# Silu with one double-width softplus, exponentials in four SBUF tiles and the dtu product in PSUM, in a scan block with mixture-of-experts layers around it

### What is the reference?

```python
def _L0_attn_ref(x, ...):
    residual = x
    out = _rmsnorm(x, norm_w)
    x_branch, z_branch = jnp.split(out @ in_proj_w.T, 2, axis=-1)      # 256 each
    xp = jnp.pad(x_branch, ((0, 0), (D_CONV - 1, 0), (0, 0)))
    x_conv = conv_b
    for k in range(D_CONV):                                             # 4 taps
        x_conv = x_conv + xp[:, k:k + L, :] * conv_w[:, k]
    x_conv = _silu(x_conv)
    x_dbl = x_conv @ x_proj_w.T                                         # 16 + 16 + 16
    dt_low, B_ssm, C_ssm = ...
    dt = jax.nn.softplus(dt_low @ dt_proj_w.T + dt_proj_b)
    A = -jnp.exp(A_log)
    # h = exp(dt * A) * h + dt * u * B;  y = sum over 16 states of h * C, + u * D
    y = _selective_scan(x_conv, dt, A, B_ssm, C_ssm, D)
    y = y * _silu(z_branch)
    return _rmsnorm(y @ out_proj_w.T + residual, norm_f_w)

def _L0_ffn_ref(x, ...):        # 8 experts of which 2 count, and a shared one
    w = sigmoid of the two largest logits, normalised to sum 1
    hidden = jnp.square(jax.nn.relu(jnp.einsum('nd,ehd->neh', xf, w1)))
    moe_out = jnp.einsum('ned,ne->nd', jnp.einsum('neh,edh->ned', hidden, w2), we)
    return moe_out + square(relu(x @ cfc.T)) @ cproj.T

x = x + 0.5 * _L0_ffn_ref(_layernorm(x), ...)
x = x + _L0_attn_ref(_layernorm(x), ...)
x = x + 0.5 * _L0_ffn_ref(_layernorm(x), ...)
```

### What was edited?

Both halves of x and z go into one tile of four halves, and one Silu instruction of ScalarE makes u and the gate of z; the z matmuls move to slots 15 and 16 and into the accumulator `pAcc`. Softplus is now max(x, 0) plus a product of exp(-|x|) and a polynomial in ln(1 + exp(-|x|)), without a branch; exponential, logarithm, two squares and two operations of VectorE each take both halves (1,024 columns). The exponentials of the scan go to four SBUF tiles, two slots ahead. The product of dtu and B stays in PSUM, in place, and is made in the slot of its own scan. The steps of the side work are laid out anew over the slots, and the expert weights of x are broadcast pair by pair as the last experts release them.

```diff
+xz = sb("xz", [P, 2 * HV, L])
+uz = [sb(f"uz{p}", [P, 2 * HV, L]) for p in range(2)]
-cr = [sb(f"cr{h}", [P, L]) for h in range(HV)]
+ab = sb("ab", [P, HV, L])
+rl = sb("rl", [P, HV, L])
+lg = sb("lg", [P, HV, L])
+dt_ = sb("dt", [P, HV, L])
-bS = [sb(f"bS{i}", [P, L]) for i in range(4)]
+aS = [sb(f"aS{i}", [P, L]) for i in range(4)]
...
-X_FIN = 12
-X_E = (3, 4, 5, 6, 7, 8, 9, 10, 11)
-X_D = (4, 6, 6, 8, 8, 9, 10, 11, 12)
-Y_LN, Y_NORM, Y_XM, Y_T = 12, 13, 14, 15
-Y_TAP = ((16, 16, 17, 17), (18, 19, 19, 19))
-Y_SIG, Y_U, Y_XP = (17, 19), (19, 20), 21
-Y_DT, Y_LG, Y_SP, Y_MIN, Y_SPLIT = (21, 23), (22, 24), (23, 24), (24, 27), (25, 28)
-Y_B, Y_C, Y_Z, Y_ZS, Y_SZ = 25, 26, (27, 28), (28, 30), (29, 31)
+UX_MM, UX_FIN, UY_T, UY_XZ, UY_DTL, UY_DT, UY_B, UY_C = 0, 9, 10, 11, 13, 14, 16, 17
+X_FIN = 11
+X_E = (0, 1, 2, 4, 5, 6, 7, 8, 9)
+X_D = (1, 2, 4, 5, 6, 7, 8, 9, 10)
+Y_LN, Y_NORM, Y_XM, Y_T = 11, 12, 13, 14
+Y_TAP = ((15, 15, 16, 16), (17, 17, 18, 18))
+Y_Z, Y_SILU, Y_XP = (15, 16), 18, 20
+Y_DT, Y_EX, Y_LG, Y_TM, Y_HI = (21, 22), 23, 24, 26, 27
+Y_DT2, Y_DTU, Y_SPLIT = (26, 26), (27, 28), (28, 29)
+Y_B, Y_C = 24, 25
...
-W_E = (19, 20, 22, 23, 24, 25, 26, 27, 28)
-W_D = (20, 22, 23, 24, 25, 26, 27, 28, 30)
-G_LN, G_NORM, G_T, G_GATE, G_BIAS, G_SWT = 4, 5, 7, 8, 8, 29
+W_E = (19, 21, 22, 23, 25, 26, 27, 28, 29)
+W_D = (20, 22, 23, 24, 26, 27, 28, 29, 30)
+G_LN, G_NORM, G_T, G_GATE, G_BIAS, G_SWT = 4, 5, 7, 8, 8, 15
 GATE, TOP, TOP_SQRT, TOP_END = 10, 11, 13, 14
 Y0_SLOT, SUM_LAG = 19, 5
+A_PE, A_ACT = 2, 2
...
     def side(n, p, parts):
         if "w" in parts:
-            spread_weights("w", n - 1)
+            store_weights("w", n - 1)
+            sp.wait_ge(w_stored["w"], n * 16)
+            for i in range(E // 2):
+                broadcast_weights("w", i)
+        if "g" in parts:
+            store_weights("x", n + 2)
         if not isinstance(n, int) or -2 < n < NB - 3:
             sp.wait_ge(x1_ok, n + 2)
             load_x(n + 3, 1 - p)
-        if "x" in parts:
-            stack(0, n + 1)
         if "g" in parts:
-            spread_weights("x", n + 2)
+            sp.wait_ge(w_stored["x"], n * 16 + 48)
+        for i in range(E // 2):
+            if i == E // 2 - 1 and "x" in parts:
+                stack(0, n + 1)
+            if "g" in parts:
+                if "w" in parts:
+                    sp.wait_ge(t_ok["w"], (n - 1) * E + 2 * i + 2)
+                broadcast_weights("x", i)
...
     def replicate_dt(n, k):
         h, s, q = selected(k)
-        g = n * NT + k
-        if later(g - 1):
-            pe.wait_ge(h_ok, g - 1)
-        pe.matmul(pA[k % 2][:], rep_sel[:, s, :], stk[0][h][:, q, :], start=True, stop=True).then_inc(dtrep_ok, 1)
-    def replicate_dtu(n, k):
-        h, s, q = selected(k)
         if k % (RG * CG) == 0:
             pe.wait_ge(stk_ok[h], n * 128 + 128)
         g = n * NT + k
         if later(g - 1):
-            pe.wait_ge(b_ok, g - 1)
+            pe.wait_ge(dA_ok, g - 1)
+        pe.matmul(pA[k % 2][:], rep_sel[:, s, :], stk[0][h][:, q, :], start=True, stop=True).then_inc(dtrep_ok, 1)
+    def replicate_dtu(n, k):
+        h, s, q = selected(k)
+        g = n * NT + k
+        if later(g - 1):
+            pe.wait_ge(h_ok, g - 1)
         pe.matmul(pU[k % 2][:], rep_sel[:, s, :], stk[1][h][:, q, :], start=True, stop=True).then_inc(durep_ok, 1)
...
         if "g" in parts and k == G_SWT:
             pe.wait_ge(sw_ok, n + 3)
             if "w" in parts:
-                pe.wait_ge(relu_ok["w"], mw + 1)
+                pe.wait_ge(swT_ok["w"], mw + 1)
             else:
                 pe.wait_ge(ex_ok["x"], mg + 1)
             weight_rows("x").then_inc(full["g"], 1)
...
+                if k == Y_Z[h]:
+                    if h == 0:
+                        pe.wait_ge(xmT_ok, m + 1)
+                    else:
+                        pe.wait_ge(zc_ok, m * HV + h)
+                    pe.matmul(pAcc[:], inzT[:, h * P:(h + 1) * P], xmT[:], start=True, stop=True).then_inc(zfull_ok, 1)
             if k == Y_XP:
-                pe.wait_ge(u_ok, m * HV + HV)
-                project((xc_ok, m * HV + HV), [xpT[:, h, :] for h in range(HV)],
-                        [u_[1 - p][h][:] for h in range(HV)])
+                pe.wait_ge(xz_ok, m * HV + HV)
+                project((silu_ok, m + 1), [xpT[:, h, :] for h in range(HV)], [u_[1 - p][h] for h in range(HV)])
...
     def iteration(n, p, parts):
         for k in range(NT):
             if k == 0 and isinstance(n, int) and n == 0:
-                replicate_dtu(n, 0)
-                replicate_dtu(n, 1)
-                replicate_dt(n, 0)
+                for first_k in range(A_PE):
+                    replicate_dt(n, first_k)
+                    if first_k == 0:
+                        replicate_dtu(n, 0)
             if k + 1 < NT:
-                replicate_dt(n, k + 1)
+                replicate_dtu(n, k + 1)
             elif more(n):
-                replicate_dt(n + 1, 0)
-            if k + 2 < NT:
-                replicate_dtu(n, k + 2)
+                replicate_dtu(n + 1, 0)
+            if k + A_PE < NT:
+                replicate_dt(n, k + A_PE)
             elif more(n):
-                replicate_dtu(n + 1, k + 2 - NT)
+                replicate_dt(n + 1, k + A_PE - NT)
...
     def dA(n, k):
-        act.wait_ge(dtrep_ok, n * NT + k + 1)
-        act.activation(pA[k % 2][:], pA[k % 2][:], ACT.Exp, scale=a_neg[:, k:k + 1]).then_inc(dA_ok, 1)
+        g = n * NT + k
+        act.wait_ge(dtrep_ok, g + 1)
+        if later(g - 3):
+            act.wait_ge(h_ok, g - 3)
+        act.activation(aS[k % 4][:], pA[k % 2][:], ACT.Exp, scale=a_neg[:, k:k + 1]).then_inc(dA_ok, 1)
...
                 if k == Y_TAP[h][TAPS - 1]:
-                    act.wait_ge(full["x"], use_x(m, UY_X + h) + 1)
-                    act.activation(xc[h][:], bank["x"][:], ACT.Identity, bias=conv_b[:, h:h + 1], scale=0.5).then_inc(xc_ok, 1)
-                if k == Y_SIG[h]:
-                    act.wait_ge(xc_ok, m * HV + h + 1)
-                    act.activation(th[h][:], xc[h][:], ACT.Tanh).then_inc(thu_ok, 1)
+                    act.wait_ge(full["x"], use_x(m, UY_XZ + h) + 1)
+                    act.activation(xz[:, h, :], bank["x"][:], ACT.Identity, bias=conv_b[:, h:h + 1]).then_inc(xz_ok, 1)
             for h in range(HV):
                 if k == Y_Z[h]:
-                    act.wait_ge(full["x"], use_x(m, UY_Z + h) + 1)
-                    act.activation(sz[1 - p][h][:], bank["x"][:], ACT.Copy, scale=0.5).then_inc(z_ok, 1)
-                if k == Y_ZS[h]:
-                    act.wait_ge(z_ok, m * HV + h + 1)
-                    act.wait_ge(pq_ok, m * HV + HV)
-                    act.activation(th[2 + h][:], sz[1 - p][h][:], ACT.Tanh).then_inc(thz_ok, 1)
+                    act.wait_ge(zfull_ok, m * HV + h + 1)
+                    act.activation(xz[:, HV + h, :], pAcc[:], ACT.Copy).then_inc(zc_ok, 1)
+            if k == Y_SILU:
+                act.wait_ge(xz_ok, m * HV + HV)
+                act.wait_ge(zc_ok, m * HV + HV)
+                if later(m - 1):
+                    for h in range(HV):
+                        act.wait_ge(yg_ok[h], m - 1)
+                act.activation(uz[1 - p][:], xz[:], ACT.Silu).then_inc(silu_ok, 1)
+                act.preload_act_table_set("natural_log_exp_and_others")
             if k == Y_XP:
-                act.preload_act_table_set("natural_log_exp_and_others")
                 act.wait_ge(full["x"], use_x(m, UY_DTL) + 1)
                 act.activation(dbl[:], bank["x"][0:XR, :], ACT.Copy).then_inc(dbl_ok, 1)
             if k == Y_B:
...
             for h in range(HV):
                 if k == Y_DT[h]:
                     act.wait_ge(full["x"], use_x(m, UY_DT + h) + 1)
-                    act.activation(ab[h][:], bank["x"][:], ACT.Abs, bias=dtb[:, h:h + 1]).then_inc(abs_ok, 1)
-                    act.activation(rl[h][:], bank["x"][:], ACT.Relu, bias=dtb[:, h:h + 1]).then_inc(rl_ok, 1)
-                    act.wait_ge(abs_ok, m * HV + h + 1)
-                    act.activation(ab[h][:], ab[h][:], ACT.Exp, scale=-1.0).then_inc(ex1_ok, 1)
-                if k == Y_LG[h]:
-                    act.wait_ge(ex1_ok, m * HV + h + 1)
-                    act.activation(dt_[h][:], ab[h][:], ACT.Ln, bias=1.0).then_inc(lu_ok, 1)
-                    act.activation(th[h][:], ab[h][:], ACT.Square, bias=l1p[:, 0:1]).then_inc(pu_ok, 1)
-                    if later(m):
-                        act.wait_ge(sz_ok, m * HV)
-                    act.activation(th[2 + h][:], ab[h][:], ACT.Identity, bias=l1p[:, 2:3], scale=L1P_1).then_inc(pz_ok, 1)
-                    act.wait_ge(pu_ok, m * HV + h + 1)
-                    act.activation(th[h][:], th[h][:], ACT.Square, bias=l1p[:, 1:2],
-                                   scale=L1P_4 ** 0.5).then_inc(pv_ok, 1)
+                    act.activation(ab[:, h, :], bank["x"][:], ACT.Abs, bias=dtb[:, h:h + 1]).then_inc(ab_ok, 1)
```

(145 more changed lines are left out.)

11 lines of the change are left out of this document (3 added, 8 removed).

### What does the profiler show before the change?

The page is one execution under the profiler, slowest core; times in us unless marked ns, Lnnn a source line. Parts: engine busy times, 40 slices in busy tenths (PEclk is TensorE's granted clock), DMA queues, the critical chain, the costliest instruction groups (busy, mean ns, idle before and its releaser), DMA issues. The chain is left out here.

```text
span 997.1 us, 9653 instructions
## 1 busy us (share of the span) xinstructions
PE 748.7 (75%) x2336; PEld 320.1 (32%) x2336; DVE 785.8 (79%) x1394; ACT 511.0 (51%) x961; POOL 485.7 (49%) x380
## 2 busy tenths in 40 slices
PE   1565786688698969968698859885997689758827
PEld 1221232234233423323333423332433333223312
DVE  0441787789989997979899997999799988998632
ACT  1226543755287536835386537753684358524312
POOL 0002643783359435944368435943496347745400
PEclk9987596769799979989899979998998989767858
DMA  4200600060204102240206011320214020302001
GB/s 133 96 12 0 169 1 11 0 170 0 77 21 138 43 1 96 51 131 0 96 0 179 1 55 41 117 64 1 85 43 137 0 86 19 76 0 86 12 27 68
DMA packets 32964, 58.39 MB, mean 59 GB/s; under 512 B 6064, under 2 KB 15504, under 8 KB 32912
## 3 DMA queue, kind: packets, MB, share of 16 engines
q1 hardware_dynamic: 31760, 56.15, 19.0%
q10 hardware_dynamic: 1152, 1.70, 0.5%
HBM read 38.70 MB, written 2.36 MB: 41 GB/s over the span
## 5 line engine op out<-in xcount | busy, mean ns | idle before, releaser
L1012 POOL TENSOR_TENSOR pS<-hS,Crep 128x512 f32<-128x512 f32 x256 | 333.9, 1309 | 347.4 <-DVE hS L763 346.6
L763 DVE TENSOR_TENSOR_SCAN hS<-pA,bS 128x512 f32<-128x512 f32 x256 | 309.6, 1210 | 21.4 <-ACT pA L563 20.8
L395 PE MATMUL pA<-stk,rep_sel 128*128 128x512 f32 x256 | 163.5, 640 | 120.3 <-DVE hS L763 120.2
L563 ACT ACTIVATE pA<-pA,a_neg 128x512 f32<-128x512 f32 x256 | 165.9, 651 | 88.7 <-PE pA L395 87.5
L755 DVE TENSOR_TENSOR bS<-pU,Brep 128x512 f32<-128x512 f32 x256 | 172.7, 675 | 25.9 <-PE pU L404 22.1
L599 ACT ACTIVATE hid<-tS 128x512 f32<-128x512 f32 x144 | 90.6, 629 | 138.4 <-DVE tS L872 131.3
L376 PE MATMUL pAcc<-hid,w2T 128*128 128x512 f32 x288 | 146.2, 599 | 1.0 <-ACT hid L599 1.0
L395 PEld LDWEIGHTS pA<-stk,rep_sel 128*128 128x128 f32 x256 | 54.3, 212 | 245.6 <-DVE hS L763 208.2
L404 PE MATMUL pU<-stk,rep_sel 128*128 128x512 f32 x256 | 115.1, 450 | 3.6 <-DMA stk<-lo 3.6
L372 PE MATMUL bank_x<-xnT_x,w1T 128*128 128x512 f32 x144 | 82.5, 656 | 7.4 <-DVE tS L872 6.6
L412 PE MATMUL pY<-pS,sum_sel 128*32 128x512 f32 x512 | 80.6, 706 | 3.5 <-POOL pS L1012 3.5
(11 more groups left out here) (149 smaller groups left out, 958.1 us busy)
## 6 DMA issues: line engine op xcount, KB each, us to landing
wbc<-w_dram_x SPq DMA_DIRECT2D x32, 512.0 KB, 5.5
wbc<-w_dram_w SPq DMA_DIRECT2D x32, 512.0 KB, 5.4
stk<-hi SPq DMA_DIRECT2D x64, 128.0 KB, 2.4
stk<-lo SPq DMA_DIRECT2D x64, 128.0 KB, 2.4
x_in<-in_x SPq DMA_DIRECT2D x8, 256.0 KB, 6.5
out<-x SPq DMA_DIRECT2D x8, 256.0 KB, 3.5
hS<-in_rep_sel ACTq DMA_DIRECT2D x2, 256.0 KB, 7.0
w1T<-in_w1T ACTq DMA_DIRECT2D x2, 256.0 KB, 8.4
```

The lines of the kernel that those rows point to most:

```text
L395: pe.matmul(pA[k % 2][:], rep_sel[:, s, :], stk[0][h][:, q, :], start=True, stop=True).then_inc(dtrep_ok, 1)
L563: act.activation(pA[k % 2][:], pA[k % 2][:], ACT.Exp, scale=a_neg[:, k:k + 1]).then_inc(dA_ok, 1)
L763: dve.tensor_tensor_scan(hS[k % 4][:], pA[k % 2][:], bS[k % 4][:], 0.0, ALU.mult, ALU.add).then_inc(h_ok, 1)
L1012: pool.tensor_tensor(pS[k % 8][:], hS[k % 4][:], Crep[p][:], ALU.mult).then_inc(p_ok, 1)
```

### What were the times without the change?

| | |
|---|---|
| time, median of 3 runs | 1003.53 us (1000.81 to 1007.12) |
| span of the profiled execution | 997.1 us |
| busy: TensorE, VectorE, ScalarE, GpSimd | 748.7, 785.8, 511.0, 485.7 us |
| first and last start of a scan | 111.1, 936.4 us |
| the 256 scans (L763) | 309.6 us, 1210 ns each; idle before them 21.4 us, 20.8 of it until ScalarE's exponential (L563) |
| the 256 products with B (L755) | 172.7 us, 675 ns each; idle before them 25.9 us |
| table loads of ScalarE | 33, 1283 ns each |

### What happened to the run time?

The kernel now needs 11.0% more time.

The changed kernel takes 1114.17 us (median of 4 runs, 1109.94 to 1117.22) beside 1002.47 us before: ratio 1.1104, 95% interval 1.1065 to 1.1143. It is 112 us slower, where 957 us was predicted.

What follows compares the result with a forecast made beforehand. The prediction took VectorE's busy time per block as the bound: 1003.5 us, less 45 of busy time, less 30 of idle time, plus 28 for dependent product-scan pairs, gives 957 us, range 928 to 990.

Steps and rivals of the forecast that it cites:

- VectorE sets the pace, so what counts is its busy time: While the scan runs: VectorE busy 93.52 of 103.00 us in one block, ahead of TensorE's 84.09, so its time counts.
- the forecast's 35: Softplus, u and sz finish on VectorE: 16 double-width operations at 2.2 us each, 35 us, replacing 79.6 us.
- the forecast's 45: VectorE over the run: 45 us less busy time, net of the removed half-width and added double-width operations.
- The 103.00 us that it took for one block: Profile window while the scan runs, taken as one block, with VectorE busy 93.52 us of it.
- ScalarE loses two of four table loads, off the path: ScalarE in each block: two of four table loads go, counted as off the path.
- The stacked copy comes later, some 6 us at each of seven borders: Block borders: low halves in slot 28, not 25, copy needed in 30; TensorE, then VectorE wait; over 1% slower given 0.09.
- 30 us of idle time saved: VectorE: 30 us saved from 39.9 idle before finishing operations and 20.8 of scan waits for ScalarE.
- The dependent pair costs 0.11 us more, 28 us in all: Product and scan of slot k, back to back on VectorE: 0.11 us more per pair, times 256, 28 us.
- The fear that without a stock of finished products every delay would reach VectorE: Slower case at block borders: products in PSUM leave no finished stock, so VectorE waits behind TensorE; over 1% slower, 0.09.
- 2.2 us for a wide operation: VectorE's double-width finishing operations: 2.2 us each, estimated from 949 to 1,625 ns at half the width.

Runs made afterwards that it cites:

- the scan's part alone: Kernel before, with only exponentials in four SBUF tiles two slots ahead and the product in place in PSUM in its scan's slot: 1014.55 us, ratio 1.012.

### Why was the prediction wrong?

The main cause: the new layout of the side work put two waits at the head of TensorE's in-order queue, once per block each: one of 4.8 us for a square that stands behind Silu and its table loads in ScalarE's queue, and one of 4.7 us for the stack's copies. With the stack's copies made independent of the softplus chain the kernel took 1069.8 instead of 1114.2 us (44 us less). With a plain copy in place of Silu and its two table loads it took 1082.3 us (32 us less). With both, and one expert's slot put back, it took 1022.5 us. These three edits together take 92 us off a kernel that had become 112 us slower. They leave out Silu, its table loads and the true values of half of dt and dtu, so 92 us is the size of the two waits with the work in front of them, not what a correct kernel would gain. Of the 112 us, the scan's part of the change, alone in the kernel before, cost 12.

- **"VectorE sets the pace, so what counts is its busy time": the step that failed.** VectorE did get less to do. The eight finishing operations per block, 79.6 us in the run, became 23.9 us (two of 1,024 columns each, 1,765 and 1,225 ns), better than the forecast's 35. Its busy time as a whole fell by 35.1 us and not by the forecast's 45, mainly because the scan's part alone adds 26.4 (785.8 to 812.2 us: product and scan no longer overlap). But its idle time grew by 153.4 us. VectorE was busy for 89 to 91% of a block (97.06 of 109.10 us in one) only as long as each result arrived before its turn; the prediction took that for a property of the kernel, where it was one of the layout. (The 103.00 us that it took for one block were a window cut short; the six full blocks between the first and the last took 106 to 110 us.)

The two operations in question, in the groups of the changed kernel:

```profile
L959 DVE SCALAR_TENSOR_TENSOR dt<-lg,dt 128x1024 f32<-128x1024 f32 x8 | 14.1, 1765 | 35.3 <-ACT dt L719 35.3
...
L961 DVE SCALAR_TENSOR_TENSOR dt<-dt,ab 128x1024 f32<-128x1024 f32 x8 | 9.8, 1225 | 0.3
```

- **"ScalarE loses two of four table loads, off the path": wrong, the other half of the failed step.** There are fewer loads (17 in the run instead of 33), but what is left is one piece of 4.5 us that nothing can enter: load 1.28, Silu over 2,048 columns 1.91, load 1.28. ScalarE is only 43% busy; that says nothing of who stands behind those 4.5 us. The square of the first expert does, TensorE waits 4.81 us for it and VectorE 7.48 us for TensorE. Before, the work was cut in halves: a load at 493.12 us, the first tanh at 494.42, then two exponentials of the scan and a square of an expert (498.13) before the second tanh at 499.37. The slot that takes 9.9 us now took 1.7. How much of this is the order of the queue was tried too: with only the second expert's step one slot earlier, as before the change, the kernel took 1104.2 us, 10 less.

- **"The stacked copy comes later, some 6 us at each of seven borders": the mechanism and size were right, its chance was not.** It was named as the strongest way to a slower kernel, at 1,030 us with other terms, and slower by over 1% was given 0.09. The last slot of a block grew from 4.3 to 10.2 us, and fell to 4.0 when the copies waited for nothing. The slots could be counted before the run: low halves made three slots later and needed in the same slot as before, eight copies issued one after the other over 5 us (586.4 to 591.4). That belonged in the sum.

- **"30 us of idle time saved": partly right for the scan, and lost elsewhere.** With the scan's part alone, VectorE's waits for the exponential fell from 20.8 to 0.6 us and those of the product for TensorE from 22.1 to 10.0, 32 us in all. In the full change the waits of the product for TensorE rose to 69.6 us instead.

- **"The dependent pair costs 0.11 us more, 28 us in all": too small.** It costs 0.18 us (0.78 from product to scan, against 0.60) in the 232 pairs that have nothing between them, some 42 us in all. The figure had been taken from operations on four columns. Less the 32 us of waits that go, that leaves 10; the scan's part alone made the kernel 12 us slower (1014.6 us). The fear that without a stock of finished products every delay would reach VectorE was not borne out: with the whole scan part put back, stock included, the changed kernel still took 1106.2 us.

- **TensorE's clock was not in the sum.** In one block the granted clock fell from 0.93 to 0.83. It is 1.00 ahead of the wait for Silu and 0.73 in the 10 us behind it, where two matmuls for the projection start 0.85 us apart and the tap matmuls of the same width, ahead of the wait, 0.43. This is a consequence of the waits: with the three edits the mean over the run is 0.861 again, against 0.819, and the four matmuls of the projection take 1.88 us there instead of 3.62. How many of the 112 us are slow matmuls and how many idle time was not measured apart. The Trainium skill, page "TensorE: Matmul & The Clock Gate", section "What's actually happening", gives 1.2 GHz as the clock of an idle or cold array and 2.4 GHz as the other level; the 0.85 against 0.43 us in this trace agree with the factor of two.

### What carries over to other kernels?

In a kernel where all engines walk one order of slots, cost a new layout by its hand-overs: for each long piece on a lightly used engine, list what stands behind it in that queue, which engine waits for that, and what stands behind the wait in turn. A busy share of 90% on one engine doesn't protect the others' work from coming onto the path. Merging four short pieces into one wide one saves loads and start-up costs but makes a block that nothing can pass; check it against the slack of the slot, and check each chain that ends in a copy by its last issue, not its first.

### What was not expected of the hardware?

- A product and the scan that reads it: 0.78 us from start to start, against 0.60 where the scan doesn't need it, though both follow each other on VectorE. A short operation that stands behind the same product and doesn't read it starts after 0.60 us too. The Trainium skill, page "VectorE: DVE Perf Modes", section "The DRAIN you can't avoid", has a chain of eight copies take the same time with a semaphore behind each as with one at the end. The runs here differ: waiting for the operation directly ahead costs 0.18 us, so the measurement decides.
- An operation of VectorE with both inputs in SBUF took longer when GpSimd was already at work as it started. The first of the two wide operations of softplus took 1.23 us in the start-up, with GpSimd idle, and 1.87 us where an operation of GpSimd was running when it started:

```profile
101.48 1.23 DVE L959 SCALAR_TENSOR_TENSOR dt<-lg,dt 128x1024 f32<-128x1024 f32 x1 [34.46 <-ACT dt L719]
```

```profile
575.25 1.29 POOL L1013 TENSOR_TENSOR pS<-hS,Crep 128x512 f32<-128x512 f32 x1 [3.32 <-DVE hS L779]
575.75 1.87 DVE L959 SCALAR_TENSOR_TENSOR dt<-lg,dt 128x1024 f32<-128x1024 f32 x1
```

All eight fit: 1.23 us once, 1.55 to 1.93 the seven times that GpSimd was busy at its start; the second wide operation, 1.22 or 1.23 us all eight times, never met one. It is the same with the operations of half the width that the change removed: `dt<-th,cr` took 0.69 us once, with GpSimd idle, and 1.67 to 1.77 us the 15 times that GpSimd was at work. A product with B, which has one input in PSUM, took its usual 0.70 us beside GpSimd (588.65 us; GpSimd from 587.56 to 588.84). So the 1,625 ns from which the prediction worked out 2.2 us for a wide operation was largely such delay, and the wide ones, of which only the first met GpSimd, cost 23.9 us and not 35. No edit was made to try it.
